# A graph network's gathers in three 16-bit parts, with narrower indicators and a count matrix of 4608 nodes

**Profile.** How to read it: one execution, slowest core, us unless ns; L and a number is a source line. 1 busy time by engine, 2 the same in 40 slices (tenths; PEclk the granted TensorE clock), 3 DMA queues, 4 the chain that set the end, 5 groups by cost and what they waited for, 6 DMA issues and landing times. The chain is left out here.

```text
span 6231.1 us, 92177 instructions
## 1 busy us (share of the span) xinstructions
PE 4909.3 (79%) x27196; PEld 3356.0 (54%) x27196; DVE 3568.4 (57%) x11840; ACT 1262.2 (20%) x2610; POOL 4663.2 (75%) x3770
## 2 busy tenths in 40 slices
PE   3777777777777777777747799998799998799997
PEld 2555555555555555555534455555455555455555
DVE  4877778777777777877748433334333334333334
ACT  0222223333333333333325100001000001000002
POOL 2888888888888888888864477777577777677776
PEclk7989999989898999989979899999899999999998
DMA  8566666666666677776769656556565655555664
GB/s 311 96 113 113 113 111 132 127 123 126 131 133 136 131 145 136 136 143 132 135 141 281 213 198 208 200 199 207 178 204 197 205 199 192 190 200 195 202 203 145
DMA packets 758307, 1039.98 MB, mean 167 GB/s; under 512 B 113696, under 2 KB 641057, under 8 KB 736366
## 3 DMA queue, kind: packets, MB, share of 16 engines
q1 hardware_dynamic: 269508, 571.03, 28.4%
q0 software_dynamic: 296896, 265.75, 26.8%
q10 hardware_dynamic: 191466, 197.79, 9.5%
HBM read 731.49 MB, written 302.73 MB: 166 GB/s over the span
## 5 line engine op out<-in xcount | busy, mean ns | idle before, releaser
L854 POOL DMA_INDIRECT sums<-total,target x1568 | 2521.6, 1608 | 529.2 <-issue 355.6
L1289 POOL DMA_INDIRECT c_rows<-g_table,src_all x2064 | 1996.7, 967 | 753.8 <-issue 670.1
L1440 PE MATMUL c_dense<-c_a_part,c_t_part 128*128 128x512 bf16 x7056 | 1558.4, 380 | 54.2 <-issue 27.8
L747 PE MATMUL ps_a<-key_at,low_at 128*128 128x448 bf16 x3962 | 864.3, 365 | 614.9 <-ACT a_out L804 342.2
L1440 PEld LDWEIGHTS c_dense<-c_a_part,c_t_part 128*128 128x128 bf16 x7056 | 693.4, 98 | 875.8 <-issue 78.9
L747 PEld LDWEIGHTS ps_a<-key_at,low_at 128*128 128x128 bf16 x3962 | 373.8, 104 | 1051.2 <-issue 448.6
L1429 PE MATMUL c_ps<-c_pick,c_rows 128*128 128x192 f32 x4128 | 787.1, 350 | 185.4 <-DMA c_rows<-g_table,src_all 185.3
L1429 PEld LDWEIGHTS c_ps<-c_pick,c_rows 128*128 128x128 f32 x4128 | 751.1, 207 | 238.0 <-DMA c_rows<-g_table,src_all 203.5
L716 PE MATMUL ps_rows<-mixed_w,mixed 128*128 128x128 f32 x3136 | 661.5, 295 | 186.1 <-DVE pick L635 186.0
L676 DVE TENSOR_SCALAR key_at<-iota_k,key_all 128x784 bf16<-128x784 f16 x1981 | 745.7, 433 | 0.2 <-issue 0.2
L1326 DVE TENSOR_TENSOR acc<-acc,c_dense 128x512 f32<-128x512 f32 x168 | 115.5, 688 | 1052.9 <-PE c_dense L1440 1052.9
(11 more groups left out here) (177 smaller groups left out, 3723.2 us busy)
## 6 DMA issues: line engine op xcount, KB each, us to landing
c_a_part<-a_matrix SPq DMA_DIRECT2D x168, 1792.0 KB
index_b<-index SPq DMA_DIRECT2D x196, 512.0 KB
a_matrix<-a_out ACTq DMA_DIRECT2D x64, 1568.0 KB, 6.3
mixed<-in_attrT SPq DMA_DIRECT2D x196, 256.0 KB
c_rows<-g_table,src_all POOLq DMA_INDIRECT x2064
c_t_part<-t_table SPq DMA_DIRECT2D x21, 1344.0 KB
part<-sums SPq DMA_DIRECT2D x100, 258.0 KB, 6.2
sums<-total,target POOLq DMA_INDIRECT x1568
```

Source lines behind the costliest of these rows:

```text
L747: last = nc.tensor.matmul(ps_a[g][:, :, :].rearrange("p a w -> p (a w)"), low_at[:, j % 2, q, :], key_at[:, j % 2, q, bank[0] * plan.part: ...
L854: pool.indirect_dma_start(sums[k], bass.IndirectOffsetOnAxis(ap=target[:, b, q:q + 1], axis=0), total[:, b, q, :], None, compute_op=ALU.ad ...
L1289: pool.indirect_dma_start(rows[:, m % RING, q, :], None, g_tables[layer % 2], bass.IndirectOffsetOnAxis(ap=src_all[:, at], axis=0)).then_i ...
L1440: last = nc.tensor.matmul(ps_d[U % 2][:, :].rearrange("f (k d) -> f k d", d=NODES_A), t_part[:, G % 2, h, piece * FEATURES:(piece + 1) * F ...
```

**Starting point.**

| | before |
|---|---|
| time, median of 3 runs | 6249.48 us (6248.52 to 6258.41) |
| profiled execution: its own time | 6233.14 us |
| its span | 6231.1 us |
| TensorE matmul (PE) busy | 4909.3 us (79%) |
| GpSimd (POOL) busy | 4663.2 us (75%) |
| VectorE (DVE) busy | 3568.4 us (57%) |
| ScalarE (ACT) busy | 1262.2 us (20%) |
| granted TensorE clock, share of full speed | 0.921 |

**Computes.**

```python
# after the first layer norm, x is [12500, 128]; loops append one edge (i, i) for each node
deg = segment_sum(ones, dst, n);  dinv = deg ** -0.5
norm = dinv[src] * dinv[dst]
h = relu(x @ lin0_w + lin0_b)
for l in range(3):
    hw = h @ conv_w[l]
    msg = hw[src] * norm[:, None]
    agg = segment_sum(msg, dst, num_segments=n) + conv_b[l]
    h = relu((agg - bn_mean[l]) * rsqrt(bn_var[l] + 1e-5) * bn_gamma[l] + bn_beta[l])
out = h @ lin1_w + lin1_b
```

**Change tried.** The plan takes 9 of the 25 chunks as dense (4608 nodes) in place of 8, so A grows and fewer edges are gathered. The table of float rows and its stores are gone: gathers fetch rows of 768 bytes from `t_table`, in three 16-bit parts, in place of 512 bytes. Each gathered tile has three 16-bit matmuls in place of a float one. The indicators are 16-bit, and after the first four super-tiles each tile but the first of a super-tile has a narrower one, at a place and of a width that the plan foresees for its position (`spreads`); a check in the setup adds to the flag that sends the program to its general way. The gathers of the next layer now wait for the store of `t_table`. The number of lanes that search for the groups' first tiles becomes a divisor of the number of groups.

```diff
-        self.dense_chunks = max(1, nodes * 8 // 12500)
+        self.dense_chunks = max(1, nodes * 9 // 12500)
...
-        lanes = min(P, self.groups)
+        self.lanes = lanes = max(x for x in range(1, P + 1) if self.groups % x == 0)
...
+        self.narrow = min(self.supers, self.gathered + 4)
+        node = lambda edge: nodes * (min(edge, edges) / edges) ** 2
+        self.spreads = {}
+        for n in range(self.gathered, self.supers):
+            begin = node(n * EDGES)
+            each = 2 * math.sqrt(nodes * max(begin, 1.0)) / edges
+            for q in range(TILES):
+                upto = q * P + P - 1
+                low = math.floor(node(n * EDGES + q * P) - begin - SIGMAS * math.sqrt(q * P) * each) - 2
+                low = 0 if n < self.narrow or q == 0 else max(0, low)
+                high = math.ceil(node(n * EDGES + upto) - begin + SIGMAS * math.sqrt(upto) * each) + 2
+                width = WINDOW - low if n < self.narrow or q == 0 else min(WINDOW - low, -(-(high - low + 1) // GRAIN) * GRAIN)
+                self.spreads[n, q] = low, width
...
-    g_tables = [dram(f"g_table{k}", [NP, FEATURES]) for k in range(2)]
...
+            def check_tiles():
+                places = t["place_all"][:, plan.narrow:, :].rearrange("p n t -> p (n t)")
+                dve.wait_ge(tiles_checked, 1)
+                dve.wait_ge(tile_at_in, 16)
+                nc.vector.tensor_tensor(tile_off[:, 0, :], tile_at[:, 0, :], places, ALU.subtract).then_inc(tiles_checked, 1)
+                nc.vector.tensor_tensor(tile_off[:, 1, :], places, tile_at[:, 1, :], ALU.subtract).then_inc(tiles_checked, 1)
+                dve.wait_ge(tiles_checked, 3)
+                for j in range(2):
+                    nc.vector.tensor_reduce(worst[:, 4 + j:5 + j], tile_off[:, j, :], AXX, ALU.max).then_inc(tiles_checked, 1)
...
-        pick = sb("pick", [P, 2, TILES, WINDOW])
-        rows = sb("rows", [P, RING, TILES, FEATURES])
+        pick = sb("pick", [P, 2, TILES, WINDOW], BF16)
+        rows = sb("rows", [P, RING, TILES, PIECES * FEATURES], BF16)
...
-                        pool.wait_ge(g_stored, (layer * NCHUNK + 1) * 16)
+                        pool.wait_ge(t_stored, (layer * NCHUNK + 1) * 16)
...
-                            pool.indirect_dma_start(rows[:, m % RING, q, :], None, g_tables[layer % 2],
+                            pool.indirect_dma_start(rows[:, m % RING, q, :], None, t_tables[layer % 2],
...
-                    last = nc.vector.tensor_scalar(pick[:, m % 2, q, :], t["iota_w"][:, :], place_all[:, n, q:q + 1], None, ALU.is_equal)
+                    low, width = plan.spreads[n, q]
+                    last = nc.vector.tensor_scalar(pick[:, m % 2, q, 0:width], t["iota_w"][:, low:low + width], place_all[:, n, q:q + 1], None,
+                                                   ALU.is_equal)
...
-                for q in range(TILES):
-                    last = nc.tensor.matmul(ps[s][:, 0:span], rows[:, r, q, :], pick[:, s, q, 0:span], start=(q == 0), stop=(q == TILES - 1))
+                for q, (low, width) in enumerate(spreads):
+                    for piece in range(PIECES):
+                        last = nc.tensor.matmul(ps[s][:, low:low + width], rows[:, r, q, piece * FEATURES:(piece + 1) * FEATURES], pick[:, s, q, 0:width],
+                                                start=(q + piece == 0), stop=(q == TILES - 1 and piece == PIECES - 1), skip_group_check=True)
...
-                act.dma_start(g_tables[(layer + 1) % 2][nodes_of(j), :].rearrange("(q p) n -> p q n", p=P), g_rows[:, :, :]).then_inc(g_stored, 16)
```

More of the change, by code:

```diff
@@ L54 @@
 PIECES = 3
+SIGMAS = 6
+GRAIN = 16
 def sizes(nodes, edges):
@@ L197, in build @@
         t["acc"] = sb("acc", [P, NP])
-        update_nodes(nc, t, ins, sums, dinv_row, x1_rows, g_tables[0], t_tables[0], NCHUNK)
-        convolve(nc, t, g_tables, t_tables, a_matrix, dinv_row, x1_rows, out, SUPERS, NCHUNK, plan)
+        update_nodes(nc, t, ins, sums, dinv_row, x1_rows, t_tables[0], NCHUNK)
+        convolve(nc, t, t_tables, a_matrix, dinv_row, x1_rows, out, SUPERS, NCHUNK, plan)
 def setup(nc, t, ins, p_table, index16, from_row, sums, NP, NCHUNK, TROWS, plan):
@@ L230, in setup @@
         iota_f = sb("iota_f", [P, plan.width])
-        LANES = min(P, plan.groups)
+        LANES = plan.lanes
         SETS = plan.groups // LANES
@@ L241, in setup @@
         short = sb("short", [P, NCHUNK])
-        worst, worse = sb("worst", [P, 4]), sb("worse", [P, 2])
+        worst, worse = sb("worst", [P, 6]), sb("worse", [P, 2])
+        NARROW = (SUPERS - plan.narrow) * TILES
+        tile_at, tile_off = sb("tile_at", [P, 2, NARROW]), sb("tile_off", [P, 2, NARROW])
         ps = [ctx.enter_context(nc.psum_tensor(f"ps{b}", [P, QUARTERS, FEATURES], F32)) for b in range(DEEP)]
@@ L249, in setup @@
         from_moved, span_in = sem("from_moved"), sem("span_in")
+        tile_at_in, tiles_checked = sem("tile_at_in"), sem("tiles_checked")
         dst_in, steps, reduced = sem("dst_all_in"), sem("wide_steps"), sem("wide_reduced")
@@ L367, in place_edges @@
                 nc.vector.tensor_tensor(t["place_all"][:, :, :], dst_c[:, :, :], t["base_f"][:, :].unsqueeze(2).to_broadcast([P, SUPERS, TILES]),
-                                        ALU.subtract)
+                                        ALU.subtract).then_inc(tiles_checked, 1)
                 nc.vector.tensor_scalar(t["low_all"][:, 0:EDGE_TILES], low_i[:, :], 0.0, None, ALU.add)
@@ L396, in find_tiles @@
                 nc.vector.tensor_tensor(over[:, :], span[:, :], most_span[:, :], ALU.subtract).then_inc(steps, 1)
+            def check_tiles():
[7 more added lines that the diff above has]
+                    nc.vector.tensor_reduce(worst[:, 4 + j:5 + j], tile_off[:, j, :], AXX, ALU.max).then_inc(tiles_checked, 1)
+                dve.wait_ge(tiles_checked, 5)
             def find_ends():
@@ L466, in _ @@
                 if slot == 16:
+                    check_tiles()
                     judge()
@@ L484, in _ @@
             act.dma_start(most_span[:, :], ins["most_span"]).then_inc(span_in, 16)
+            act.dma_start(tile_at[:, :, :].rearrange("p a t -> p (a t)"), ins["tile_at"].to_broadcast([P, 2 * NARROW])).then_inc(tile_at_in, 16)
             act.dma_start(t["cols"][:, :], ins["cols"]).then_inc(rest_in, 16)
@@ L892, in pipeline, with update_nodes @@
         step(k, lambda d: (k - d, (k - d) % 2, (k - d) // 2) if 0 <= k - d < chunks else None)
-def update_nodes(nc, t, ins, sums, dinv_row, x1_rows, g_table, t_table, NCHUNK):
+def update_nodes(nc, t, ins, sums, dinv_row, x1_rows, t_table, NCHUNK):
     ident, ones, acc = t["ident"], t["ones"], t["acc"]
@@ L927, in update_nodes @@
         sem = lambda name: ctx.enter_context(nc.semaphore(name))
-        part_in, x_in, x1_stored, g_stored = ([sem(f"{x}{b}") for b in range(2)] for x in ("part_in", "nx_in", "x1_stored", "g_stored"))
+        part_in, x_in, x1_stored = ([sem(f"{x}{b}") for b in range(2)] for x in ("part_in", "nx_in", "x1_stored"))
         (pair01, pair23, biased, summed, clipped, inverted, diagonals, meaned, mean_ready,
@@ L1123, in step @@
                     nc.scalar.activation(acc[:, bass.ds(c * CHUNK, CHUNK)], flat(pd), ACT.Copy).then_inc(acc_ready, 1)
-                    act.wait_ge(g_stored[b], used * 16 + 16)
                     if c >= 2:
@@ L1137, in step @@
                     act.wait_ge(g_ready, c + 2)
-                    act.dma_start(g_table[bass.ds(c * CHUNK, CHUNK), :].rearrange("(q p) n -> p q n", p=P),
-                                  g_rows[:, b, :, :]).then_inc(g_stored[b], 16)
                     act.wait_ge(t_stored[b], used * 16 + 16)
@@ L1152, in _ @@
                 act.sem_inc(x1_stored[b], 16)
-                act.sem_inc(g_stored[b], 16)
                 act.sem_inc(t_stored[b], 16)
@@ L1157, in _ @@
                 act.wait_ge(x1_stored[b], (NCHUNK + 1 - b) // 2 * 16 + 16)
-                act.wait_ge(g_stored[b], (NCHUNK + 1 - b) // 2 * 16 + 16)
                 act.wait_ge(t_stored[b], (NCHUNK + 1 - b) // 2 * 16 + 16)
@@ L1194, in project_chunk, with convolve @@
     return nc.tensor.matmul(ps_cols, weights, hs_c, start=True, stop=True)
-def convolve(nc, t, g_tables, t_tables, a_matrix, dinv_row, x1_rows, out, SUPERS, NCHUNK, plan):
+def convolve(nc, t, t_tables, a_matrix, dinv_row, x1_rows, out, SUPERS, NCHUNK, plan):
     acc, src_all, place_all = t["acc"], t["src_all"], t["place_all"]
@@ L1231, in convolve @@
         dense_done, dense_added = sem("dense_done"), sem("dense_added")
-        scaled, h_ready, hs_ready, projected, g_ready, acc_ready, g_stored, first_piece, split, t_stored = (sem(x) for x in (
-            "scaled h_ready hs_ready projected g_ready acc_ready g_stored first_piece split t_stored").split())
+        scaled, h_ready, hs_ready, projected, g_ready, acc_ready, first_piece, split, t_stored = (sem(x) for x in (
```

(18 more changed lines are left out.)

**Effect.** Run time went down by 2.5%.

The changed kernel takes 6096.24 us (median of 4 runs, 6094.02 to 6101.26), the kernel before 6250.41 us beside it: a ratio of 0.9752, 95% interval 0.9735 to 0.9769. The forecast was 6110 us, from 6010 to 6225.

The account below looks back on a forecast made before the run. GpSimd's gathers and TensorE both run near their limit, GpSimd bounding more of the layer afterwards. -180 us for three layers, against 20 us message stage, 10 us setup and 10 us later release, gives 6110 us, 8 in 10 within 6010 to 6225.

Parts of the forecast that it names:

- The gather's price: GpSimd's gathers in the convolution layers: 768-byte rows cost what 512-byte ones do, so its stream shrinks 72 us to 817 us.
- the rival: Convolution layers, strongest way to slower: wider rows make each gather cost GpSimd 1.6 us, 7200 us in all; slower 0.11.
- TensorE at 802 us a layer: Convolution layers: TensorE's need after gaining dense units, losing float sums and adding narrow sums, about 802 us, just under GpSimd.
- The narrow sum: TensorE's 79 new sums a layer, 24 narrow 16-bit matmuls each: taken as 1.8 us each, 142 us a layer.
- The float sums that went: TensorE's old sums in each convolution layer: 86 x 2.60 = 224 us a layer lost.
- 170 us for the layers and their boundaries: Three convolution layers: 180 us credited as gain, with 10 us charged for the gathers' later release at two boundaries.
- The credit of 60 us a layer out of 72: Convolution layers: GpSimd bounds more of the layer, so 60 of its stream's 72 us are credited, -180 us for three.
- the later release: Two layer boundaries: gathers are released later, charged 10 us.
- 20 us for the message stage: Message stage, which goes by GpSimd's 1568 scatters: 20 us charged for some 192 more tiles of VectorE work.
- 10 for the setup: Setup: the tile check and two more search sets, charged 10 us.
- 72 and 37 us: VectorE in the message stage: 192 more tiles at 377 ns each, about 72 us, and 37 us of low indicators.
- 30 us of loss ahead of them: Ahead of the layers: charges of 20 us for the message stage and 10 us for the setup.

**Why the prediction was right.**

**The main cause.** In a convolution layer two streams run side by side through a ring of four super-tiles (a super-tile is eight gathers of 128 rows): GpSimd's gathers, and TensorE's work, which is the sums of the gathered rows and the dense units. Before, both filled the layer almost wholly: in the second layer, of 918 us, 883 us lay between the first gather and the last and TensorE was busy for 817 us. The change shortened both, and the three layers became 184.6 us shorter in all because of that. The fewer gathers set the size of the gain, the cheaper sums let it through. Neither part alone gives it: the 16-bit parts and narrow sums without the larger count matrix kept 688 gathers a layer and gained 35 us, the larger count matrix alone gained 63 us, and the two together gained 154 us. Counted over the three layers alone, the parts and narrow sums took 26.1 us away, the larger count matrix 93.5, and both together 184.6. The second layer of each kernel shows it; the tail is the time from a layer's last gather to the next layer's first:

| kernel | gathers | first to last gather, us | tail, us | TensorE busy, us | TensorE's wait for rows, all layers, us |
|---|---|---|---|---|---|
| before | 688 | 882.7 | 35.6 | 817 | 185.4 |
| parts and narrow sums, 8 chunks | 688 | 874.5 | 33.9 | 696 | 490.2 |
| float rows, 9 chunks | 632 | 843.6 | 43.9 | 839 | 7.2 |
| parts, full-width sums, 9 chunks | 632 | 821.5 | 46.0 | 801 | 50.7 |
| the changed kernel | 632 | 808.8 | 43.6 | 731 | 234.4 |

The column on the right tells which stream waits for the other: with float rows and nine chunks TensorE waits 7 us and GpSimd waits 118 us for a free place in the ring; in the changed kernel TensorE waits 234 us and GpSimd 34 (14 before). What the missing float table and its stores give beside the cheaper matmuls was not separated.

**The gather's price, and the rival.** The forecast took a gather to cost GpSimd the same for 768 bytes a row as for 512, and named as the way to slower that it would cost 1.6 us, like the scatter of 516-byte rows, for 7200 us in all. In the second layer the gathers start 1.282 us apart now and 1.285 us before: the step from 512 to 768 bytes a row does not show in GpSimd's price. The DMA engines took the extra bytes too. Their share in that layer rose from 0.59 to 0.71 (to 0.65 with the wider rows alone, to 0.64 with the larger count matrix alone), and the gathers did not slow down.

**Who bounds the layer afterwards.** The forecast put TensorE at 802 us a layer, just under GpSimd at 817. In the second layer GpSimd took 809, TensorE 731. Two terms of TensorE's sum were mis-sized. The narrow sum was taken as 1.8 us for a super-tile, from bounds of 0.65 and 2.4 us, and costs 267.3 us / 237 = 1.13 us on average; the upper bound gave each matmul a weight load of 98 ns to itself, but in the trace these loads overlap and start 25 ns apart at 48 columns. The float sums that went were taken at 2.60 us, their time without a wait, and had cost 787.1 us / 258 = 3.05 us on average. The order of the two streams came out as forecast, but the size of the lead matters. In the kernel with full-width indicators TensorE is busy for 801 us, what the forecast expected, and there the three layers are only 151.5 us shorter than before. So with the forecast's own figure for TensorE its 170 us for the layers and their boundaries would have been 18 us too high, where now they are 15 too low; the cheaper narrow sum made that good by luck. The credit of 60 us a layer out of 72 was near what came out: the layers gained 53.9, 65.9 and 64.8 us. In the second, the gather stream gave 73.9 us and the longer tail took 8.0 back.

**The tail.** In the second layer it is 34 to 36 us in the two kernels of eight chunks and 44 to 46 us in the three of nine, whichever table the next layer's gathers wait for. So it belongs to the nine chunks and not to the later release, for which the forecast charged 10 us over two boundaries. The traces show what lengthens it. After the last gather the chunks whose sums are whole are still projected by the next layer's weights, one after another, 8 to 10 us apart. With eight chunks three such projections start there (at 5302.8, 5310.7 and 5320.4 us before the change), with nine it is four (at 5217.3, 5227.0, 5236.6 and 5246.3 us in the changed kernel): the plan starts them at least two units or super-tiles apart, and with the ninth dense chunk one more of them falls behind the last gather. No kernel with another spacing was run.

**Ahead of the layers.** The forecast charged 20 us for the message stage and 10 for the setup. The first gather moved by 47.6 us: 8.6 before the first scatter (163.0 to 171.6 us), 41.1 between the first scatter and the last (3030.4 to 3071.5 us), and 2.1 less in the node update. Most of it follows the ninth chunk too: the larger count matrix alone moved the first gather by 37.8 us, the parts and narrow sums alone by 7.0 us. The setup's part comes for the most part with the ninth chunk, which needs two more search sets, and not with the tile check: the first scatter starts at 169.3 us with the larger count matrix alone, and at 163.0 us, as before, in the kernel of eight chunks, which has the check. The mis-sized term is the 20 us for the message stage, where 192 more tiles of edges go into the count matrix. VectorE's own work for them was near the forecast: the `key_at` and `low_at` groups together rise by 114 us (745.7 and 359.3 to 824.3 and 394.8), forecast were 72 and 37 us. About a third of it shows in the stage's length, where the forecast let less than a fifth show; in GpSimd's scatter rows it is 28.0 us more idle and 11.4 us more busy. Which wait brings the idle time isn't told apart.

**The sum.** The forecast had 170 us of gain in the layers with their boundaries and 30 us of loss ahead of them; the traces have 184.6 and 47.6. The two misses, 15 and 18 us, cancelled by luck: 140 us forecast, 137.0 us between the two spans. The medians differ by 154 us, since the profiled execution of before, 6233.1 us, was itself 17 us under the median of 6250.4.

**What to carry to other kernels.**

When two streams through a ring are both near the length of a stage, time the relief of each alone and of both: the one that is relieved alone mostly waits more (here 35 us and 63 us of gain alone, 154 us together), and its wait for the other (TensorE's for rows, GpSimd's for ring slots) names the one that bounds. Moving work from one to the other pays in full only when the receiver is relieved in the same change. A gather that costs GpSimd the same for wider rows, as here for 768 bytes in place of 512 at a DMA share of 0.71, can read a 16-bit split that another part of the kernel already stores, and the float table can go.

**What the runs showed of the hardware beyond that.**

**The relieved engine lost some of its clock.** The granted TensorE clock in the second layer was 0.97 where TensorE was busy without a gap (float rows, nine chunks), 0.94 before, 0.92 in the changed kernel and 0.87 with eight chunks and cheap sums, where TensorE waited most. The timeline of the changed kernel shows it after one wait (start us, duration us, engine, line, [idle before]):

```profile
4711.46 1.60 PE L1458 MATMUL c_ps<-c_pick,c_rows 128*128 128x192 bf16 x24 [5.55 <-DMA c_rows<-t_table,src_all]
...
4712.87 11.13 PE L1470 MATMUL c_dense<-c_a_part,c_t_part 128*128 128x512 bf16 x42
...
4713.28 0.15 PEld L1470 LDWEIGHTS c_dense<-c_a_part,c_t_part 128*128 128x128 bf16 x1 [0.28 <-issue]
...
4713.71 0.15 PEld L1470 LDWEIGHTS c_dense<-c_a_part,c_t_part 128*128 128x128 bf16 x1 [0.28 <-issue]
...
4723.84 0.96 PE L1458 MATMUL c_ps<-c_pick,c_rows 128*128 128x192 bf16 x24
```

After 5.55 us without work the sums take 1.60 us and the first matmuls of the dense unit come 0.43 us apart for 512 columns, the pace of the lower level, 1.2 GHz; the unit takes 11.13 us in place of 9.06, and the next sums, without a wait, take 0.96 us. TensorE was waiting for rows in any case, so this should have cost the kernel little; no run isolates it.

**Narrow matmuls follow their columns down to 64.** A matmul's recorded time runs on beside the next one (183 ns at 48 columns, with the next start 25 ns on), so its price is read from start to start. The dense unit after the last sums above starts 0.80 us behind them:

```profile
4724.64 2.54 PE L1470 MATMUL c_dense<-c_a_part,c_t_part 128*128 128x512 bf16 x11
```

In the trace of the changed kernel's layers the median from one start to the next is 216 ns at 512 columns, 83 at 192, 29 at 64 and 25 at 48, or 0.42, 0.43, 0.45 and 0.52 ns a column; at 32 columns it is 25 ns again. Each of these matmuls has its own weight load. The Trainium skill (TensorE: Matmul & The Clock Gate, Back-to-back issue gap) gives N / 2.4 + 2.5 ns for a warm matmul by itself, 216 ns at 512 columns, with which these rows agree down to 64 columns, and a sustained 131 ns for 512 columns in a stream, which no dense unit here reaches. At 48 columns the formula would give 22.5 ns.

**Narrow indicators relieve VectorE by less than their columns.** From the start of one indicator instruction to the next the median is 229 ns at 192 columns, with float and with 16-bit indicators, 163 ns at 64 and 154 ns at 48. A quarter of the columns saves a third of the time. All indicators of the three layers took VectorE 478.9 us with 1896 of 192 columns and take 356.9 us with 1896 of the planned widths.
